# State-space mixer and MLP on one core: the clamp value read from PSUM, and the output projection as three fp32r products

### Which function is being tuned?

```python
zxbcdt = xn @ W_in                       # 256 -> z (4096), x (4096), B, C, dt
xbc = silu(causal_conv1d(xbc, conv_w, conv_b))            # 4 taps
dt = softplus(dt + dt_bias)
dA_cs = cumsum(dt * A)                                    # per head, 64 heads of 64 channels
diff = dA_cs[:, :, :, None] - dA_cs[:, :, None, :]
L = exp(where(lower_triangle, diff, -inf))
Y = einsum('bcign,bcjgn,bcijgh,bcjghp->bcighp', Cm, Bm, L, dt * x)   # and the state across chunks
yg = (Y + D * x) * silu(z)
yn = yg * rsqrt(mean(yg * yg) + eps) * norm_w
out = x_in + yn @ W_out + ffn(xn)                         # ffn: 6 blocks 256 -> 1024 -> 256
```

### What does the change do?

Four things change, all in `mix`.

1. `exponents` is a `scalar_tensor_tensor` in place of a `tensor_scalar`: the clamp value -80 is no longer an immediate but a column of a PSUM bank, `floor`, which DVE fills once, broadcast along the row. The scalar is read from `tokpar` directly, and the copy to `stok` goes. The bank comes from `pt`, which has one bank now in place of two.
2. `output_rows` makes, for each of its matmuls of plain fp32, three fp32r products: high·high, high·low, low·high. The high parts are rounded copies (`high` for `yg`, `o_hi` for the weights, both on ACT), the low parts the differences (`low`, `o_lo`, both on POOL, 128x512 each). `low` has four calls a tile, `o_lo` one a pair.
3. `yg` shrinks to one buffer per block, since `ghi` and `glo` hold what the projection reads; `gate` now waits for the square and the `low` of the tile before. The weights are scaled in place in `oraw`, and SP waits for `o_split` (before: `o_scaled`) ahead of the next pair's load.
4. The `step` functions of PE, ACT, DVE and POOL have new orders.

```diff
-        stok = sb("stok", [P, 2, TILES, HPT])
-        osc = sb("osc", [P, 2, DM])
+        ohi = sb("ohi", [P, 2, DM], F32R)
+        olo = sb("olo", [P, 2, DM], F32R)
-        yg = sb("yg", [P, 2, 2, TOK])
+        yg = sb("yg", [P, NB, BLK])
+        ghi = sb("ghi", [P, 2, TOK], F32R)
+        glo = sb("glo", [P, 2, TOK], F32R)
-        pt = [ps(f"pt{i}") for i in range(2)]
+        pt = ps("pt")
+        floor = ps("floor")
...
-                wait_past(sp, o_scaled, 2 * q)
+                wait_past(sp, o_split, q)
...
+            def o_lo(c):
+                if c < 0 or c >= NCT or c % 2 == 0:
+                    return
+                pool.wait_ge(o_hi_done, c // 2 + 1)
+                pool.tensor_tensor(olo[:], oraw[:, :, 0:DM], ohi[:].bitcast(F32),
+                                   ALU.subtract).then_inc(o_split, 1)
+            def low(c, b):
+                if not 0 <= c < NCT:
+                    return
+                t = tile_of(c)
+                pool.wait_ge(ghi_done, NB * t.c + b + 1)
+                pool.tensor_tensor(glo[:, t.par, cols(b)], yg[:, b, :],
+                                   ghi[:, t.par, cols(b)].bitcast(F32),
+                                   ALU.subtract).then_inc(glo_done, 1)
...
-                wait_past(pe, xtok_copied, n - 1)
+                wait_past(pe, xtok_copied, n)
...
-                    pe.wait_ge(gated, NB * (2 * q + 1) + b + 1)
-                    pe.wait_ge(o_scaled, 2 * q + 2)
+                    pe.wait_ge(glo_done, NB * (2 * q + 1) + b + 1)
+                    pe.wait_ge(o_split, q + 1)
...
-                        last = pe.matmul(dst, yg[:, q % 2, e, r], osc[:, e, :], start=(e == 0),
-                                         stop=(e == 1))
+                        pe.matmul(dst, ghi[:, e, r], ohi[:, e, :], start=(e == 0), stop=False)
+                        pe.matmul(dst, ghi[:, e, r], olo[:, e, :], start=False, stop=False)
+                        last = pe.matmul(dst, glo[:, e, r], ohi[:, e, :], start=False, stop=(e == 1))
...
+            def o_hi(c):
+                if c < 0 or c >= NCT or c % 2 == 0:
+                    return
+                q = c // 2
                 wait_past(act, o_done, 2 * NB * q)
+                act.wait_ge(o_scaled, 2 * q + 2)
+                act.copy(ohi[:], oraw[:, :, 0:DM]).then_inc(o_hi_done, 1)
+            def high(c, b):
+                if not 0 <= c < NCT:
+                    return
+                t = tile_of(c)
+                act.wait_ge(gated, NB * t.c + b + 1)
+                wait_past(act, o_done, 2 * NB * (t.pair - 1) + 2 * (b + 1))
+                act.copy(ghi[:, t.par, cols(b)], yg[:, b, :]).then_inc(ghi_done, 1)
...
-            def s_by_tokens(t):
+            dve.memset(floor[:], -CAP).then_inc(floor_set, 1)
+            dve.wait_ge(floor_set, 1)
...
-                        last = dve.tensor_scalar(dec[:, b % 2, s, h, k], srow[:, half, h, i],
-                                                 stok[:, t.par, tile, h:h + 1], -CAP,
-                                                 ALU.subtract, ALU.max)
+                        last = dve.scalar_tensor_tensor(
+                            dec[:, b % 2, s, h, k], srow[:, half, h, i],
+                            tokpar[:, tile, HPT * c + h:HPT * c + h + 1],
+                            floor[:, 0:1].broadcast_to([P, k.stop - k.start]), ALU.subtract, ALU.max)
...
-                wait_past(dve, sq_done, n - 4 * NB + 1)
-                wait_past(dve, o_done, 2 * NB * (t.pair - 2) + 2 * (b + 1))
-                dve.tensor_tensor(yg[:, t.pair % 2, t.par, cols(b)], py[b % 2][:], zt[:, t.par, cols(b)],
+                wait_past(dve, sq_done, n - NB + 1)
+                wait_past(dve, glo_done, n - NB + 1)
+                dve.tensor_tensor(yg[:, b, :], py[b % 2][:], zt[:, t.par, cols(b)],
...
             def step(c):
-                add_rows(c - 1, 2)
-                tap(c, 2, 2)
...
+                gate(c - 1, 2)
+                add_dx(c - 1, 3)
```

More of the change, by code:

```diff
@@ L581, in mix @@
         sq_done = sem("sq_done")
+        ghi_done = sem("ghi_done")
+        glo_done = sem("glo_done")
+        o_hi_done = sem("o_hi_done")
+        o_split = sem("o_split")
         sq_added = sem("sq_added")
@@ L669, in step @@
             def step(c):
+                add_square(c - 1, 0)
+                low(c - 1, 0)
+                times_g(c, 0, 0)
+                low(c - 1, 1)
+                times_g(c, 0, 1)
+                times_g(c, 1, 0)
                 add_square(c - 1, 1)
-                times_g(c, 1, 0)
                 times_g(c, 1, 1)
                 times_g(c, 2, 0)
+                times_g(c, 2, 1)
+                o_lo(c)
+                w_lo(c + 2)
                 add_square(c - 1, 2)
-                times_g(c, 2, 1)
+                low(c - 1, 2)
+                times_g(c, 3, 0)
                 add_square(c - 1, 3)
-                times_g(c, 3, 0)
-                w_lo(c + 2)
                 times_g(c, 3, 1)
-                times_g(c + 1, 0, 0)
-                times_g(c + 1, 0, 1)
-                add_square(c, 0)
+                low(c - 1, 3)
             steps(step)
@@ L791, in _ @@
             for t in range(TILES):
-                last = pe.matmul(pt[0][:, t:t + 1], sqacc[:, t * P:(t + 1) * P], onesq[:, 0:1],
+                last = pe.matmul(pt[:, t:t + 1], sqacc[:, t * P:(t + 1) * P], onesq[:, 0:1],
                                  start=True, stop=True)
@@ L852, in square @@
                 wait_past(act, sq_added, n - 1)
-                act.activation(sq[:, b % 2, :], yg[:, t.pair % 2, t.par, cols(b)], ACT.Square).then_inc(sq_done, 1)
+                act.activation(sq[:, b % 2, :], yg[:, b, :], ACT.Square).then_inc(sq_done, 1)
             def copy_tokens(c, b):
@@ L885, in step @@
                 decays(c, 0, 0)
+                conv0(c + 1, 0)
+                high(c - 1, 1)
+                conv0(c + 1, 1)
                 decays(c, 0, 1)
-                w_hi(c + 2)
+                decays(c, 1, 0)
                 copy_tokens(c, 0)
-                decays(c, 1, 0)
                 decays(c, 1, 1)
                 square(c - 1, 1)
-                conv0(c + 1, 0)
-                conv0(c + 1, 1)
+                square(c - 1, 2)
+                copy_tokens(c, 1)
                 decays(c, 2, 0)
-                copy_tokens(c, 1)
+                w_hi(c + 2)
                 conv0(c + 1, 2)
+                decays(c, 2, 1)
+                square(c - 1, 3)
+                high(c - 1, 2)
+                scale_o(c + 1)
+                high(c - 1, 3)
+                o_hi(c)
                 copy_tokens(c, 2)
-                decays(c, 2, 1)
                 decays(c, 3, 0)
-                square(c - 1, 2)
-                copy_tokens(c, 3)
-                square(c - 1, 3)
                 conv0(c + 1, 3)
+                high(c, 0)
                 decays(c, 3, 1)
                 silu_x(c + 1, 0)
+                silu_x(c + 1, 1)
             steps(step)
@@ L1011, in step @@
                 exponents(c, 2, 1)
+                add_rows(c, 1)
+                exponents(c, 3, 0)
+                tap(c + 1, 2, 1)
                 add_dx(c, 0)
-                tap(c + 1, 1, 3)
-                exponents(c, 3, 0)
+                tap(c + 1, 2, 2)
+                gate(c, 0)
                 exponents(c, 3, 1)
-                gate(c, 0)
-                tap(c + 1, 2, 1)
-                add_rows(c, 1)
+                tap(c + 1, 3, 1)
+                tap(c + 1, 2, 3)
+                tap(c + 1, 3, 2)
+                tap(c + 1, 3, 3)
+                add_dx(c, 1)
+                exponents(c + 1, 0, 0)
+                gate(c, 1)
+                add_rows(c, 2)
+                add_dx(c, 2)
+                exponents(c + 1, 0, 1)
+                exponents(c + 1, 1, 0)
             steps(step)
             dve.wait_ge(ms_done, 1)
-            dve.tensor_scalar(meansq[:], pt[0][:, 0:TILES], 1.0 / DI, EPS, ALU.mult,
+            dve.tensor_scalar(meansq[:], pt[:, 0:TILES], 1.0 / DI, EPS, ALU.mult,
                               ALU.add).then_inc(ms_copied, 1)
```

73 lines of the change are left out of this document (28 added, 45 removed).

### What does the profiler show before the change?

One profiled execution on the slowest core, in us unless ns is written; L12 is line 12 of the kernel. 1 busy time (PEld: TensorE's weight loads), 2 busy tenths in 40 slices (PEclk: granted clock), 3 DMA queues, 4 the chain that ended last, 5 costly groups with the idle time before them and its releaser, 6 DMA issues. The chain is left out here.

```text
span 1615.4 us, 25959 instructions
## 1 busy us (share of the span) xinstructions
PE 1496.2 (93%) x8920; PEld 1200.1 (74%) x8920; DVE 1199.4 (74%) x2565; ACT 1019.4 (63%) x1620; POOL 938.8 (58%) x619
## 2 busy tenths in 40 slices
PE   6678999999999999999999998999999999999998
PEld 4556667666667666676666666789998998999988
DVE  7878788788788787887887887356676677677752
ACT  6557767767767677677676775366555555555542
POOL 4256677667766776776677667563535263343560
PEclk9889999999999999999999999899999999999999
DMA  4322223223232222222332311220100101020011
GB/s 134 105 85 99 66 86 99 66 85 99 70 103 76 92 86 72 92 86 73 97 93 70 108 65 53 71 74 1 63 1 27 36 0 62 0 75 0 0 53 40
DMA packets 50152, 107.52 MB, mean 67 GB/s; under 512 B 13249, under 2 KB 25793, under 8 KB 48449
## 3 DMA queue, kind: packets, MB, share of 16 engines
q1 hardware_dynamic: 50048, 106.21, 20.6%
HBM read 101.47 MB, written 4.72 MB: 66 GB/s over the span
## 5 line engine op out<-in xcount | busy, mean ns | idle before, releaser
L657 POOL TENSOR_TENSOR mix_dec<-mix_dec,gmat 128x768 f32<-128x768 f32 x256 | 466.6, 1836 | 222.4 <-ACT mix_dec L844 222.4
L517 DVE SCALAR_TENSOR_TENSOR xt<-mix_pa,conv,xt 128x510 f32<-128x510 f32 x372 | 263.9, 735 | 140.5 <-ACT xt L817 139.3
L1365 DVE TENSOR_TENSOR mlp_hlo<-mlp_h,mlp_hhi 128x512 fp32r<-128x512 f32 x192 | 208.2, 1086 | 184.8 <-ACT mlp_hhi L1297 184.6
L844 ACT ACTIVATE mix_dec<-mix_dec 128x768 f32<-128x768 f32 x256 | 209.6, 842 | 188.8 <-DVE mix_dec L943 188.3
L943 DVE TENSOR_SCALAR mix_dec<-srow,mix_stok 128x256 f32<-128x256 f32 (+1 forms) x1024 | 260.8, 327 | 27.0 <-PE mix_py L740 23.1
L740 PE MATMUL mix_py<-mix_dec,mix_xtok 128*64 128x256 f32 (+1 forms) x2048 | 213.3, 340 | 68.6 <-POOL mix_dec L657 36.9
L1292 ACT ACTIVATE mlp_h<-mlp_p,mlp_b1c 128x512 f32<-128x512 f32 x192 | 132.0, 687 | 203.7 <-PE mlp_p L501 197.8
L740 PEld LDWEIGHTS mix_py<-mix_dec,mix_xtok 128*64 128x64 f32 x2048 | 130.4, 138 | 166.8 <-ACT mix_xtok L862 81.9
L758 PE MATMUL mix_po<-mix_osc,mix_yg 128*128 128x256 f32 x1024 | 250.0, 389 | 0.0
L501 PE MATMUL mix_pa<-xhi,whi 128*128 128x512 f32 x496 | 220.7, 445 | 16.2 <-DVE xt L517 16.2
L1258 PE MATMUL mlp_p<-mlp_w2hi,mlp_hhi 128*128 128x256 f32 x768 | 218.7, 285 | 3.2 <-DVE acc L1424 3.2
(11 more groups left out here) (122 smaller groups left out, 2534.2 us busy)
## 6 DMA issues: line engine op xcount, KB each, us to landing
srow<-cs_rows SPq DMA_DIRECT2D x128, 512.0 KB, 4.6
wraw<-w_xz SPq DMA_DIRECT2D x32, 256.0 KB, 5.2
w1raw<-w SPq DMA_DIRECT2D x6, 1028.0 KB, 5.0
mlp_w2raw<-w SPq DMA_DIRECT2D x6, 1024.0 KB, 6.9
mix_oraw<-w_out SPq DMA_DIRECT2D x16, 257.0 KB, 2.7
prep_hid<-hidden SPq DMA_DIRECT2D x4, 512.0 KB, 5.6
xn_rows<-prep_hid SPq DMA_DIRECT2D x4, 512.0 KB, 2.9
mlp_res<-xn_rows SPq DMA_DIRECT2D x1, 2048.0 KB, 10.2
```

The lines of the kernel that those rows point to most:

```text
L517: return dve.scalar_tensor_tensor(d[:, :, k:SEQ], s[:, :, 0:SEQ - k], weight, d[:, :, k:SEQ], ALU.mult, ALU.add)
L657: pool.tensor_tensor(d, d, g, ALU.mult).then_inc(g_done, 1)
L844: act.activation(d, d, ACT.Exp, scale=-1.0).then_inc(dec_done, 1)
L1365: dve.tensor_tensor(hlo[:, j, :], h[:, j % 4, :], hhi[:, j, :].bitcast(F32), ALU.subtract).then_inc(hlo_done, 1)
```

### What were the times without the change?

| | us |
|---|---|
| median of 3 runs | 1621.53 (1615.85 to 1621.72) |
| the profiled execution | 1617.42 |
| span of its instructions | 1615.4 |
| PE busy | 1496.2 (93%) |
| DVE busy | 1199.4 (74%) |
| ACT busy | 1019.4 (63%) |
| POOL busy | 938.8 (58%) |

### What was predicted before the run?

POOL's work and DVE's exponents taking turns, 28.4 of 29.57 us, with PE at 27.5, were the bound; 31 steps gaining 2.27 give 70 us off the profiled 1617.4, 1547, plus 2: 1549, range 1518 to 1588.

### What happened to the run time?

The kernel now needs 5.8% less time.

The changed kernel takes 1524.84 us (median of 4 runs, 1522.89 to 1526.93), the kernel before 1620.45. The ratio is 0.9415, with a 95% interval of 0.9391 to 0.9439. The profiled execution took 1524.01 us, 93.2 us of span less than before. Forecast were 1549, in a range from 1518 to 1588.

A forecast was written before the change was run, and what follows sets the result against it.

The forecast's parts named there:

- What bounds the kernel before: Old mixer step: POOL's work and DVE's exponents hold a shared resource for 28.4 of 29.57 us, with PE at 27.5.
- The turns: DVE's exponents and copy to stok wait for POOL's instructions and the reverse; together 28.4 us of a 29.57 us step.
- The loop of the new order: Closed loop over PE and DVE in the new mixer step: 27.3 us, gaining 2.27 a step; chance 0.50.
- hops: Passing from engine to engine in the closed loop over PE and DVE, put at 0.3 us a step.
- POOL alone: Rival: the loop has slack, so POOL's 26.3 us is the mixer step; about 1518 us, chance 0.17.
- waits return: Rival: PE again idles 2.1 us in each mixer step, making it 28.3 us; 1580 us, chance 0.22.
- Still taking turns: Rival: the new exponents on DVE still hold POOL off, 36.9 us a step; 1844 us, chance 0.04.
- Broadcast at half rate: Rival: an exponent call takes 2.1 us, putting DVE at 32.5 us a step; 1710 us, chance 0.03.
- The terms: Per mixer step: DVE 26.3, POOL 26.3, PE 26.2, ACT 23.7 us; exponent call 1.32, output rows gain 0.31 a call.
- The waits costed at nothing: In the new step, gate for low, transposes for one bank, ACT's o_hi and SP's o_split: no cost for these four.
- The ends: Behind the mixer's last product: 11.3 us waiting for POOL plus 2.9 of PE, 14.2, no change, plus or minus 3.

The follow-up runs named there:

- old_short_squares: The kernel before with POOL's sum of squares over 32 of the 512 columns of each block; 1613.8 us, ratio 0.9977, step still 29.57 us.
- old_floor_psum: The kernel before with one transpose bank and the clamp value in PSUM, old order, fp32 rows; 1658.96 us, against 1638.79 for its control with only the one bank.
- immediate_fp32_rows: The changed kernel with the immediate clamp and plain fp32 output rows again, leaving the new orders, tokpar scalars and one transpose bank; 1750.7 us, ratio 1.0815.
- floor_in_sbuf: The changed kernel with the clamp value in one SBUF column instead of a PSUM bank, same operation otherwise; 2013.7 us, ratio 1.2440 to the kernel before.
- new_order_immediate: The changed kernel with the exponents as tensor_scalar with an immediate clamp again, scalar still from tokpar; 1904.6 us, ratio 1.1762 to the kernel before.

### Why was the prediction right, and where not?

**What bounds the kernel before: wrong.** The step that failed is "Taken together they hold whatever they share for 20.7 + 4 x 1.93 = 28.4 of 29.57 us, 96%. This, with PE at 27.5, is the bound of the mixer." The turns are real; that they fill 96% is not what set the step. With a fifth of POOL's work gone the step stayed (old_short_squares), and with the turns gone, at the price of longer exponents, it grew against its control (old_floor_psum). The chain that closes in the trace runs over DVE, ACT and PE. One reading under that step was wrong too: POOL's start at 524.87, 0.21 us behind the end of the exponents, was taken for the other engine's turn, but the bracket of that row, [4.73 <-ACT mix_dec L844], says that POOL waited there for ACT's exponential. The total did not suffer, since the forecast worked out the new step from the new order and took the old one as measured. Part 1 is needed all the same, but for the new order: without it that order loses more than it gains (immediate_fp32_rows).

**The loop of the new order: right, 0.6 too long.** Forecast were 24.3 on PE, 2.7 on DVE and 0.3 for hops, 27.3. Measured, DVE's part is 493.73 - 490.97 = 2.76 and PE's 517.66 - 493.73 = 23.93, both with their hops: 26.69. The 0.6 lies in PE's term and the hops: PE's busy time is 26.04 and not 26.2, the stretch off the loop holds about 2.1 us of work and not 1.9, and the rest is the hops, which are in the measured parts already. The rival "POOL alone" had named pipeline tails counted as work as a reason; no run shows how much they are. With 0.6 x 31 = 19 us this is most of the miss of 24.

**POOL alone, waits return: fallen.** POOL's work is 26.33 a step, as worked out, and taking 4 us off changes nothing. Idle time of PE is 0.66 a step, against 2.1 before.

**Still taking turns: fallen, with a price that was itself too low.** The changed kernel shows no stretched exponent. Had it happened, 2014 us were to be paid (floor_in_sbuf), not 1844: the sum of busy times has neither the uneven turns nor PE's lower clock in it. **Broadcast at half rate** has fallen as well: a call takes 1.30 us, not 2.1.

**The terms.** Exponents 475 and 341 ns (forecast 0.48 and 0.35 us), a call 1.30 (1.32); DVE 26.1 (26.3), POOL 26.3 (26.3), ACT 23.2 (23.7), PE 26.0 (26.2); output rows 0.29 a call (0.31), by the run without them. Per 128 columns an exponent now takes 134 ns more, against 78 before: 1.7 times, and the call 1.4 times. The waits costed at nothing cost nothing: none of `gate` for `low`, of `tokens` for the one bank, or of ACT's `o_hi` for the output rows is among the listed waits of a steady stretch from 300 to 800 us. The bank is free only in this order: in the old one it costs 0.66 a step.

**The ends: 4.6 us longer, outside the 3.** From the last tile's first gate to the end it is 607.6 us, 603.0 before, and 600.7 with fp32 rows in the new order. PE waits for POOL's queue at the end, and after that runs slowly, as rows of PE and windows of the changed kernel show:

```profile
922.93 1.55 PE L769 MATMUL mix_py<-mix_dec,mix_xtok 128*64 128x256 f32 x8 [4.53 <-POOL mix_dec L681]
925.83 1.55 PE L769 MATMUL mix_py<-mix_dec,mix_xtok 128*64 128x256 f32 x8 [1.35 <-POOL mix_dec L681]
929.50 0.58 PE L787 MATMUL mix_po<-mix_ohi,mix_ghi 128*128 128x256 f32 x1 [2.12 <-POOL mix_glo L670]
```

```profile
920.00:930.00 10.00, 3.59 (x18) 2.12 (x19) 2.04 (x3) 2.29 (x4) 10.00 (x8) 0.55 0.01 2
930.00:935.00 5.00, 5.00 (x27) 5.00 (x27) 1.35 (x3) 1.21 (x3) 3.15 (x3) 0.53 0.00 0
935.00:940.00 5.00, 5.00 (x44) 5.00 (x43) 2.71 (x4) 0.45 (x1) 3.81 (x3) 1.00 0.01 2
```

PE is busy for 3.6 of 10 us, the granted clock is 0.55 and 0.53, the lower level, and the output rows run at it until it is back at 1.00 close to 935. Their matmuls start 0.21 us apart there and 0.12 apart at the full clock; over the 22 of them from 929.9 to 934.6 that is about 2 us of the 4.6 (an estimate). The forecast had counted POOL's nine operations, and not what the wait does to the clock. Against this the first tile's gate comes 5.3 us earlier (90.0 against 95.4 us), which the forecast did not have; all runs of the new order with the clamp in PSUM show it (88.8 to 90.4), the others don't (95.2 to 98.2). Why is not shown. That these two terms nearly cancel is luck.

**Together.** 31 steps give 92.4 us, the start 5.3, the end takes 4.6: 93.1 of 93.2.

### What carries over to other kernels?

Engines or resources whose busy times add up to nearly the step need not set it: follow the waits back through one step until they return to where they began, and take load off the suspect before naming it. The parts of such a change have no worth of their own: the clamp in PSUM costs 20 us in the old order and brings 201 in the new one (1750.7 to 1549.55), and the products in halves bring 25 with it and cost 154 without it (1750.7 to 1904.6), so each was tried in both. Where three engines are busy for 26 of 26.7 us, moving one line out of the closing loop brings 0.03, since the next loops stand right behind it.

### What was not expected of the hardware?

Turns are not shared evenly: in new_order_immediate the 256-column exponents go from 366 ns in the kernel before to 686 and the 128-column ones from 288 to 767, while POOL's products keep their 1.84 us. One column in SBUF, broadcast along the row, is enough for an exponent to be held up beside POOL (890 ns on the mean against 475 with the same column in PSUM). And a wait of some 4 us on PE cost more than its length, in immediate_fp32_rows and at the end of the changed kernel, since the work behind it ran at 0.5 of the full clock.
